# GpSimd's clears of the value tile and of the rows of ones wait for the eight first normalisations

### Which function is being tuned?

```python
x = x + attn_a(layernorm(x))   # 16 heads of 8 channels, full softmax over 1024 tokens, grouped projections
x = x + ffn(layernorm(x))      # 8 experts of 512, the best 2 weighed by a softmax
x = x + attn_b(layernorm(x))   # buckets of 64 with the bucket before, then a GELU MLP of 512
x = x + ffn(layernorm(x))      # the same experts again
```

### Which lines change?

GpSimd's wait for all eight tiles of XN moves from ahead of the biased residual to ahead of the clear of Vs. Nothing else changes.

```diff
             norm_power(g, 0, 4, 1, rstd)
             norm_power(g, 4, 8, 2, rstd)
+            g.wait_ge(S("na_normed"), NT)
             nc.gpsimd.memset(Vs[:, :, :, :], 0.0).then_inc(S("vs_zero"), 1)
             g.wait_ge(S("vs_zero"), 1)
             nc.gpsimd.memset(Vs[:, :, :, D:D + 1], 1.0).then_inc(S("vs_set"), 1)
...
             nc.gpsimd.memset(KA[MAXROWS, :, :], 1.0).then_inc(S("ka_ones"), 1)
...
             nc.gpsimd.tensor_scalar(hbv[:, :], bvb, hm[:, 1:2], None, ALU.mult).then_inc(S("hbv_set"), 1)
-            g.wait_ge(S("na_normed"), NT)
             for t, n in ((0, P), (1, P), (2, BK)):
                 nc.gpsimd.tensor_tensor(X[0:n, t, :], X[0:n, t, :], bpa[0:n, :], ALU.add).then_inc(S("x_biased"), 1)
```

### What does the profiler show before the change?

How to read it: one execution, slowest core, us unless ns; L and a number is a source line. 1 busy time by engine, 2 the same in 40 slices (tenths; PEclk the granted TensorE clock), 3 DMA queues, 4 the chain that set the end, 5 groups by cost and what they waited for, 6 DMA issues and landing times.

```text
span 223.0 us, 3809 instructions; the slowest of 8 cores (219.9 to 223.0 us)
## 1 busy us (share of the span) xinstructions
PE 192.9 (86%) x1392; PEld 122.2 (55%) x1392; DVE 148.4 (67%) x283; ACT 132.4 (59%) x316; POOL 71.2 (32%) x98
## 2 busy tenths in 40 slices
PE   7205999814999999999899999998999989999994
PEld 2103444501343333333235989997589857699993
DVE  2896488902869779775404878897398631676892
ACT  2200556721687888888865786774356745396760
POOL 0894000000000799995001110335676012110251
PEclk9655799985799999999999999999999999999999
DMA  5400003163108322234000009000000000005000
GB/s 111 133 0 0 0 14 119 52 158 95 56 29 249 149 97 94 96 115 165 7 3 0 0 5 208 29 0 3 0 0 3 1 3 0 3 0 171 23 0 24
DMA packets 5456, 12.33 MB, mean 55 GB/s; under 512 B 486, under 2 KB 3230, under 8 KB 5086
## 3 DMA queue, kind: packets, MB, share of 16 engines
q1 hardware_dynamic: 5438, 12.09, 18.5%
HBM read 10.98 MB, written 1.11 MB: 54 GB/s over the span
## 4 chain that ended last, share of the span: by engine, by line
PE 62%; DVE 12%; DMA 9%; POOL 5%; ACT 5%; issue 3%; SPq 2%; POOLq 1%; DVEq 0%; ACTq 0%
PE ps L1230 9%; PE ps L1214 9%; PE ps L1185 7%; PE ps L364 6%; PE ps L382 5%; DVE XN L267 5%; DMA QZ<-qst 4%; POOL acc L604 4%; PE ps L1293 3%; DMA qst<-partq 3%; DVE GL L499 2%; DMA X<-in_x 2%; PE ps L316 2%; PE ps L1302 2%; PE ps L1069 2%
## 5 line engine op out<-in xcount | busy, mean ns | idle before, releaser
L959 DVE TENSOR_REDUCE mx<-ps 128x1 f32<-128x1024 f32 x40 | 47.9, 1221 | 11.2 <-PE ps L1185 10.9
L453 ACT ACTIVATE G<-ps,later 128x320 f32<-128x320 f32 (+1 forms) x64 | 27.5, 497 | 11.7 <-PE ps L364 11.0
L1230 PE MATMUL ps<-QZ,KA 98*128 98x320 bf16 x128 | 32.0, 313 | 0.3 <-ACT even L796 0.2
L796 ACT ACTIVATE even<-ps 128x320 f32<-128x320 f32 x64 | 23.8, 441 | 14.1 <-PE ps L1230 14.0
L796 ACT ACTIVATE odd<-ps 128x320 f32<-128x320 f32 x64 | 24.7, 436 | 6.9 <-PE ps L1230 6.3
L1185 PE MATMUL ps<-KA,QZ 96*128 96x512 bf16 x64 | 20.7, 411 | 9.0 <-DMA QZ<-qst 8.2
L499 DVE TENSOR_TENSOR GL<-G,GH 128x640 fp32r<-128x640 f32 (+1 forms) x32 | 26.3, 833 | 2.8 <-ACT GH L462 1.0
L1230 PEld LDWEIGHTS ps<-QZ,KA 98*128 98x128 bf16 x128 | 11.4, 100 | 28.7 <-ACT even L796 11.6
L1214 PE MATMUL ps<-odd,Vs 128*32 128x320 f32 x128 | 24.5, 444 | 0.0
L1214 PE MATMUL ps<-even,Vs 128*32 128x320 f32 x128 | 23.4, 445 | 0.1
L604 POOL TENSOR_TENSOR acc<-acc,yw 128x320 f32<-128x320 f32 (+1 forms) x14 | 12.4, 884 | 34.9 <-DVE yw L507 34.0
(11 more groups left out here) (211 smaller groups left out, 379.6 us busy)
## 6 DMA issues: line engine op xcount, KB each, us to landing
WR<-in_ffn_w SPq DMA_DIRECT2D x8, 512.0 KB, 3.3
CB<-m_combs SPq DMA_DIRECT2D x1, 1280.0 KB, 7.9
later<-in_later SPq DMA_DIRECT2D x1, 1123.0 KB, 8.7
CB<-m_combs SPq DMA_DIRECT2D x1, 1024.0 KB, 6.1
kst<-partk SPq DMA_DIRECT2D x3, 192.0 KB
X<-in_x SPq DMA_DIRECT2D x2, 256.0 KB, 4.1
KA<-kst SPq DMA_DIRECT2D x1, 384.0 KB
qst<-partq SPq DMA_DIRECT2D x3, 120.0 KB
```

The costliest lines, as they stand in the source:

```text
L453: nc.scalar.activation(G[e % 2][:, f, 0:n], ps[:, UB[f], 0:n], ACT.Gelu, bias=b1e[:, e, f:f + 1]).then_inc(S("gelu_out"), 1)
L796: nc.scalar.activation(EX[p % 2][:, s, j, :], ps[:, SB[k % 3], 0:TQ], ACT.Exp).then_inc(S("exp_done"), 1)
L959: nc.vector.tensor_reduce(mx[:, p % 2, c:c + 1], ps[:, bank:bank + 2, :].rearrange("p a n -> p (a n)"), AX, ALU.max, negate=True).then_inc ...
L1230: nc.tensor.matmul(ps[:, SB[k % 3], 0:TQ], KA[0:STACK + MAX_PARTS, p, s * P:(s + 1) * P], QZ[0:STACK + MAX_PARTS, p, j, :], start=True, st ...
```

### How long did it take before?

| what | before |
|---|---|
| median of 3 runs | 232.75 us |
| lowest and highest run | 232.13 and 242.63 us |
| span of the profiled execution (slowest core) | 223.0 us |
| spans of the 8 cores in it | 219.9 to 223.0 us |
| PE, DVE, ACT, POOL busy | 86%, 67%, 59%, 32% |
| granted clock, 8.44 to 19.46 us | 0.50 |
| PE busy, 8.44 to 19.46 us | 0.69 of 11.02 us |

### What was predicted before the run?

Near the start everything was taken to wait for VectorE, with TensorE almost idle, so that time lay wholly on the path. 232.75 - 9.7 + 1.0 = 224.0 us, between 221.5 and 227.5; faster by over 2% 0.87.

### Faster or slower?

New time over old: 0.967, so faster.

| | before | after | ratio, 95% interval |
|---|---|---|---|
| first comparison, medians of all 4 runs each | 233.39 us | 224.17 us | 0.967 [0.961, 0.974] |
| second comparison, beside the last experiment | 226.0 us | 216.0 us | 0.957 [0.953, 0.961] |
| first transpose of the second half of x in the two profiled executions, median of the 8 cores | 19.3 us | 9.3 us | |

The kernel is faster. The two rows also differ in TensorE's granted clock: its mean over a run after was 0.87 to 0.89 on four cores or more in the first row, and 0.94 to 0.97 on every core in the second.

What follows compares the result with a forecast made beforehand.

Steps and rivals of the forecast that it cites:

- The gain of 9.7 us on the path: Near the start: four late normalisations take some 1.2 us instead of 10.90, ending near 9.7 instead of 19.4.
- copies out of PSUM pass: VectorE's copies out of PSUM, beside the moved clears, were expected not to wait for them.
- the way to no gain that the prediction named: Copies out of PSUM also wait; first_q copied at about 20.6; 2.8 us left, 230.0 us; within 2% given 0.10.
- the clears come in time: Moved clears end near 20.6 us; nothing reads the value tile or rows of ones before about 28 us.
- the loss of 1.0 us at the small copy QH<-QZ: Copy comes at 18.4, stands 2.2 us until 20.6, delaying the partk copy and first maxima; 1.0 us taken as lost.

Runs made afterwards that it cites:

- the last experiment: The change, with the clear of KA's rows of ones also waiting for the first copy QH<-QZ, against the kernel after: 215.4 us beside 216.0, ratio to before 0.954.

### Why was the prediction right?

The cause of the gain is that four late normalisations no longer meet GpSimd's clears. Before, two of VectorE's four writes of XN, the normalised tiles, for the second half of x stood for 3.5 and 7.14 us, until the clear of the value tile (3.51 us) and that of the rows of ones (6.92 us) ended; the four took 10.90 us. After, they take 1.13 us. That is 9.8 us. The medians measured first are 9.2 us apart (233.39 to 224.17; the ratio, 0.967 [0.961, 0.974], makes 7.6 us of 232.75, between 6.1 and 9.1), those measured later 10.0 us (226.0 to 216.0, ratio 0.957 [0.953, 0.961]).

It is shown by halves. With only the clear of the rows of ones moved behind the normalisations the kernel gained 7.0 us, and the longest write took 3.5 us, the length of the clear left in place. With only the clears of the value tile moved it gained 3.2 us, and the longest took 7.03 us. The halves make 10.2 us. With the clear of the rows of ones in its old place but cut into eight pieces, GpSimd was busy there for 7.28 us rather than 6.92, and 6.7 us were gained all the same; the write that had taken 7.14 us took 1.17, beside a first piece of 0.95. So a write waits for the end of the one clear that it meets, and neither for GpSimd to be idle nor in proportion to its work.

The Trainium skill, "SBUF — State Buffer", section "Who interferes with whom", says that VectorE shares one pair of SBUF ports with GpSimd as an exclusive lock for the whole instruction, and names copies, casts and tensor_scalar instructions in a two-port mode as those that can ask for it. The traces agree, 7.14 us against a clear of 6.92. The same section says that a reduction never asks for the pair; the traces bear that out too (next paragraph).

Point by point. The gain of 9.7 us on the path was right: 10.90 to 1.13 us. That copies out of PSUM pass was right: the copies XT took 0.69 us inside the clear of the value tile and first_q 0.49 inside that of the rows of ones, as before, so the way to no gain that the prediction named (these copies wait too, 230.0 us) did not come about. It was inferred from the reductions, all 40 of 1212 to 1225 ns before, some of them while GpSimd split weights. That was thin, because none of the rows read had a copy out of PSUM beside a clear, and reductions are another kind of instruction; here it held with some luck. That the clears come in time was right: they end near 20.2 us, and the first product that reads the rows of ones starts at 28.0.

The forecast of 224.0 us is closer to the 224.17 measured than its working deserves. Its gain of 8.7 us lies between the 7.6 that the first ratio gives and the 10.0 measured later.

The term taken most loosely was the loss of 1.0 us at the small copy QH<-QZ, from SBUF to SBUF, expected to stand 2.2 us and to hold up the copy of partk, which TensorE reads. It stood 2.0 to 4.8 us on the eight cores, longest where TensorE's clock was high and the copy came sooner, and on six of them the chain of waits passes through it. With the clear of the rows of ones also behind this copy, which then took 0.19 us, the kernel's cores were 0.98 us (0.3 to 1.6) shorter on average, so the size was right for the mean core. The time is that of the slowest core; in the profiled execution its clock was lower (0.88) and the copy off the chain. The times differ by 0.6 us (216.0 and 215.4), with the ratios' intervals overlapping (0.957 [0.953, 0.961] and 0.954 [0.950, 0.958]). So no step failed; what the slowest core loses of this 1.0 us stays open between nothing and all.

The sum leaves something over: with the copy free, the mean span is 10.6 us shorter than before (222.24 to 211.64), and the normalisations account for 9.8. On three of the eight cores of the change, and on five with the copy free, TensorE's transposes of the second half took 273 ns instead of the 421 of before, the upper level of the clock (on one of the three the granted clock was 1.00 from 8.7 to 12 us; on a core with 421 ns it was 0.66). TensorE stood idle ahead of them for under 1 us instead of over 10; but on the other cores the idle time was as short and they took 421 ns. Where the other 0.8 us comes from was not tried by a run and stays open.

### What carries over to other kernels?

A long GpSimd clear is not free because GpSimd has time: while it runs, VectorE's copies and scalings from SBUF to SBUF stand, and the profile shows that as busy VectorE time. Look for a maximum far above the median of one line that equals the length of a GpSimd instruction; then move that instruction behind the short work, beside work that reads PSUM, or cut it into pieces (6.7 of 10 us here by cutting the longer of two clears). After moving it, look at what it meets at its new place.

### What did the runs show of the hardware?

- A clear of 2 partitions by 8192 bfloat16 elements took 6.92 us on GpSimd, and one of 128 partitions by 4096 float32 elements 3.51 us: 0.84 and 0.86 ns for each element of a partition. One of 128 by 2048 float32 later in the kernel took 1.87 us (0.91 ns). Here the count along the partition sets the time, neither the bytes nor the number of partitions, and two rows of ones were the dearest clear.
- Eight clears of an eighth each took 7.28 us in all, 0.36 more than the one.
- Behind a held copy VectorE went on with instructions that read PSUM: one copy and two maxima of 1.2 us each ended within 3 ns of the copy that had stood 4.80 us. Their results were late all the same for whoever waited for their end (TensorE 1.77 us).
- The same copy stood 2.04 us on one core and 4.80 on another of the same execution, as the clock granted to TensorE (0.88 and 1.00 in this stretch) moved its start within the clear: a faster engine met more of the held time.
